# One register load per slot, a store two slots forward, and slot one-hots made by ScalarE in phase B

### What is the reference?

```python
edge_index = stack([src, dst])
h = maximum(layernorm(x), 0)
x = x + sage2(h, W_self0, W_neigh0, b0, W_self1, W_neigh1, b1)  # phases A, B: relu(h@W_self + mean_of_sources@W_neigh + b), twice
h = maximum(layernorm(x), 0)
x = x + segment_sum(h[src], dst, N)                             # phase C
h = maximum(layernorm(x), 0)
x = x + relu(segment_sum of h[src] @ weight[edge_type] + h @ self_loop_w.T)  # phase D
h = maximum(layernorm(x), 0)
x = x + segment_sum(h[src] * edge_weight[:, None], dst, N)      # phase E
```

### Which lines change?

Three things are changed. VectorE no longer loads the registers of a round at its start; each slot's `spreading` is followed by the load of one register (the chunk number of the slot four further on in phases with `relate`, of the next slot elsewhere). Phase E's store is issued with `(store, 2)` instead of `(store, 0)`. Phase B (`sage` without `bias`) now takes the `relate`/`placing` route of C and E, with four `place` buffers instead of two.

```diff
@@ -500,11 +500,12 @@
         sums = C * wide_d
         q = lambda name: f"{tag}_{name}"
         hot = sb(q("hot"), [128, NCH, C])
-        if chained:
+        by_act = chained or (sage and not bias)
+        if by_act:
             rel, apart = sb(q("rel"), [128, U, K]), sb(q("apart"), [128, 2, K, 128])
         else:
             behind = sb(q("behind"), [128, 128])
-        held = U if chained else 2
+        held = U if by_act else 2
         place = sb(q("place"), [128, held, K, 128])
         spread = sb(q("spread"), [128, 2, K, C, wide_d])
         agg = sb(q("agg"), [128, U, C, wide_d])
@@ -593,29 +594,26 @@
                 elif more and (u + ahead) % U == 0:
                     stage(r + (u + ahead) // U)
 
-        def steps(eng, stages, begin_round=None):
-
-            def round_of(n, i, more):
-                for u in range(U):
-                    m = None if n is None else n + u
-                    if begin_round and u == 0:
-                        begin_round(i * U if n is None else n)
-                    step(m, u, i, stages, more)
+        def steps(eng, stages):
+
+
 
             last = eng.value_load(iters[0:1, 0:1], min_val=NG, max_val=-(-SMAX // U))
-            for n in range(-max(s[1] for s in stages) // U * U, U, U):
-                round_of(n, n // U, True)
+            for n in range(-max(s[1] for s in stages), U):
+                step(n, n % U, n // U, stages, True)
             counted = [s[1] for s in stages if len(s) > 2]
             begin = 1
             if counted:
                 begin = (NPAIR - 1 - U - max(counted)) // U + 1
                 with eng.Fori(1, begin) as i:
-                    round_of(None, i, True)
-                for n in range(begin * U, NG * U, U):
-                    round_of(n, n // U, True)
+                    for u in range(U):
+                        step(None, u, i, stages, True)
+                for n in range(begin * U, NG * U):
+                    step(n, n % U, n // U, stages, True)
                 begin = NG
             with eng.Fori(begin, last) as i:
-                round_of(None, i, False)
+                for u in range(U):
+                    step(None, u, i, stages, False)
 
         def land(eng, sems, per_use, ahead):
 
@@ -822,12 +820,13 @@
             elif bias:
                 steps(act, [(activate, 1), (evacuate, 2), (store(act), 0)])
             elif sage:
-                steps(act, [(store(act), 0)])
+                steps(act, [(placing, 7), (store(act), 0)])
             else:
-                steps(act, [(placing, 7), *of_edges, (store(act), 0)])
-            if norm:
+                steps(act, [(placing, 7), *of_edges, (store(act), 2)])
+            if chained:
                 land(act, stored, 1, 2)
-                land(act, h_stored, 1, 0)
+                if norm:
+                    land(act, h_stored, 1, 0)
             elif not relational:
                 land(act, stored, n_out, 0)
 
@@ -835,28 +834,30 @@
         def _(dve):
             v = nc.vector
 
-            chunk_registers = [dve.alloc_register(q(f"chunk{k}")) for k in range(2 * U - 1 if chained else U)]
-            chunks = []
-
-            def load_chunks(n):
-
-                skip = max(0, -5 - n) if isinstance(n, int) else 0
-                wanted = chunk_registers[skip:]
-                chunks[:] = [None] * len(chunk_registers)
-                if wanted:
-                    dve.load(wanted, ids[0:1, 2, bass.ds(n + 5 + skip, len(wanted))])
-                    chunks[skip:] = [dve.snap(reg, min_val=0, max_val=T) for reg in wanted]
+            chunk_registers = [dve.alloc_register(q(f"chunk{k}")) for k in range(U)]
+
+            def load_chunk(n, u):
+
+                dve.load(chunk_registers[u], ids[0:1, 2, bass.ds(n, 1)])
+
+            def chunk_of(u):
+
+                return dve.snap(chunk_registers[u], min_val=0, max_val=T)
 
             def relate(n, u, r):
-                c0 = chunks[U - 1 + u]
+                if isinstance(n, int) and n < U:
+                    load_chunk(n, u)
+                c0 = chunk_of(u)
                 until(dve, placed[u], r)
                 v.tensor_scalar(rel[:, u, :], edges[:, bass.ds(c0, K), 1:2].rearrange("p k w -> p (k w)"), base[:, bass.ds(n, 1)], None, ALU.add).then_inc(related[u], 1)
 
             def spreading(n, u, r):
-                c0 = chunks[(u - 1) % U]
+                if isinstance(n, int) and n == 0 and not by_act:
+                    load_chunk(n, u)
+                c0 = chunk_of(u)
                 w, c = before(u, r, 2)
                 until(dve, summed[w], c)
-                if not chained:
+                if not by_act:
                     v.scalar_tensor_tensor(out=place[:, u % 2, :, :], in0=edges[:, bass.ds(c0, K), 1:2].to_broadcast([128, K, 128]), scalar=base[:, bass.ds(n, 1)],
                                            in1=behind[:, :].unsqueeze(1).to_broadcast([128, K, 128]), op0=ALU.add, op1=ALU.is_equal).then_inc(placed[u], 1)
                 if relational:
@@ -867,6 +868,10 @@
                 rows = far[:, bass.ds(c0, K), 0:wide_d].unsqueeze(2).to_broadcast([128, K, C, wide_d])
                 picks = hot[:, bass.ds(c0, K), :].unsqueeze(3).to_broadcast([128, K, C, wide_d])
                 v.tensor_tensor(spread[:, u % 2, :, :, :], rows, picks, ALU.mult).then_inc(spread_made[u], 1)
+                if by_act:
+                    load_chunk(n + U, u)
+                else:
+                    load_chunk(n + 1, (u + 1) % U)
 
             def edge_sum(g):
                 until(dve, landed, g + 1)
@@ -1040,15 +1045,15 @@
             else:
                 early, late = [], []
             if degrees:
-                steps(dve, [(add_up, 3), (clamp, 3), (add_own, 2), (invert, 3), (average, 3), (spreading, 5)], load_chunks)
+                steps(dve, [(add_up, 3), (clamp, 3), (add_own, 2), (invert, 3), (average, 3), (spreading, 5)])
             elif relational:
-                steps(dve, [(kinds, 14, "pair"), (add_up, 3), (choose, 10, "pair"), (mix, 1), (spreading, 5)], load_chunks)
+                steps(dve, [(kinds, 14, "pair"), (add_up, 3), (choose, 10, "pair"), (mix, 1), (spreading, 5)])
             elif norm:
-                steps(dve, [(relate, 8), *early, (centre, 2), (variance, 1), (add_up, 3), *late, (total, 3), (reciprocal, 0), (last, 0), (spreading, 5)], load_chunks)
+                steps(dve, [(relate, 8), *early, (centre, 2), (variance, 1), (add_up, 3), *late, (total, 3), (reciprocal, 0), (last, 0), (spreading, 5)])
             elif sage:
-                steps(dve, [(add_up, 3), (mix, 1), (average, 3), (add_own, 2), (spreading, 5)], load_chunks)
+                steps(dve, [(relate, 8), (add_up, 3), (mix, 1), (average, 3), (add_own, 2), (spreading, 5)])
             else:
-                steps(dve, [(relate, 8), *early, (add_up, 3), *late, (spreading, 5)], load_chunks)
+                steps(dve, [(relate, 8), *early, (add_up, 3), *late, (spreading, 5)])
 
 
 def load_weights(nc, io, keepers):
```

### What did one profiled run look like?

The page is one execution under the profiler, slowest core; times in us unless marked ns, Lnnn a source line. Parts: engine busy times, 40 slices in busy tenths (PEclk is TensorE's granted clock), DMA queues, the critical chain, the costliest instruction groups (busy, mean ns, idle before and its releaser), DMA issues. The chain is left out here.

```text
span 4950.7 us, 92674 instructions
## 1 busy us (share of the span) xinstructions
PE 3541.4 (72%) x16161; PEld 2546.7 (51%) x16161; DVE 3849.9 (78%) x9615; ACT 1459.0 (29%) x3623; POOL 3224.6 (65%) x2754
## 2 busy tenths in 40 slices
PE   5888888705999994666646666666999997466667
PEld 3444444404666663444424444445888886355555
DVE  6788888725898987999968888886888887466666
ACT  1222222101222220000015555553333331355545
POOL 2777777777777607777548888105888881677740
PEclk9677777757999998888878888888999999788889
DMA  1222222203444434555534444333444443233332
GB/s 39 91 91 91 90 88 89 70 2 100 141 141 141 138 118 123 154 154 154 149 85 122 120 121 120 103 107 83 122 123 122 122 122 110 73 101 103 102 90 93
DMA packets 536130, 533.21 MB, mean 108 GB/s; under 512 B 107762, under 2 KB 485618, under 8 KB 536052
## 3 DMA queue, kind: packets, MB, share of 16 engines
q1 hardware_dynamic: 255284, 252.16, 16.9%
q10 hardware_dynamic: 192960, 214.26, 12.6%
q0 software_dynamic: 87808, 66.01, 7.5%
HBM read 288.61 MB, written 243.43 MB: 107 GB/s over the span
## 5 line engine op out<-in xcount | busy, mean ns | idle before, releaser
L678 POOL DMA_INDIRECT far<-X,edges x784 | 908.8, 1159 | 437.4 <-issue 232.3
L678 POOL DMA_INDIRECT far<-Y,edges x784 | 913.7, 1165 | 402.5 <-issue 227.7
L678 POOL DMA_INDIRECT far<-H,edges x392 | 600.8, 1533 | 383.3 <-POOLq L47 264.2
L704 PE MATMUL B_ps_sum<-B_spread,B_place 128*128 128x256 f32 x1278 | 393.4, 454 | 267.4 <-DVE B_spread L869 129.8
L150 POOL DMA_INDIRECT placed_dst<-load,row x392 | 402.2, 1026 | 188.7 <-issue 119.2
L150 POOL DMA_INDIRECT placed_src<-load,row x392 | 397.5, 1014 | 119.6 <-issue 119.6
L704 PEld LDWEIGHTS B_ps_sum<-B_spread,B_place 128*128 128x128 f32 x1278 | 263.9, 221 | 396.9 <-DVE B_place L860 195.1
L704 PE MATMUL A_ps_sum<-A_spread,A_place 128*128 128x260 f32 x1278 | 333.3, 397 | 184.4 <-DVE A_spread L869 132.7
L349 DVE SCALAR_TENSOR_TENSOR junk<-iota,blk,acc 128x208 f32<-128x208 f32 x784 | 332.7, 425 | 162.2 <-PE acc L211 140.4
L702 PE MATMUL C_ps_sum<-C_xb,ident 128*128 128x256 f32 x418 | 174.2, 505 | 349.0 <-DVE C_spread L869 216.9
L704 PE MATMUL C_ps_sum<-C_spread,C_place 128*128 128x256 f32 x1254 | 376.2, 445 | 0.0
(11 more groups left out here) (250 smaller groups left out, 8265.0 us busy)
## 6 DMA issues: line engine op xcount, KB each, us to landing
D_hb<-H SPq DMA_DIRECT2D x216, 128.0 KB
E_xb<-X SPq DMA_DIRECT2D x216, 128.0 KB
A_hb<-S SPq DMA_DIRECT2D x213, 128.0 KB
B_hb<-S SPq DMA_DIRECT2D x213, 128.0 KB
D_xb<-X SPq DMA_DIRECT2D x213, 128.0 KB
B_xb<-in_x SPq DMA_DIRECT2D x212, 128.0 KB
C_xb<-X SPq DMA_DIRECT2D x212, 128.0 KB
Y<-A_made ACTq DMA_DIRECT2D x208, 128.0 KB
```

Of the source, the lines that this page charges most:

```text
L678: nc.gpsimd.indirect_dma_start(out=far[:, c, 0:D], out_offset=None, in_=io[rows_of][0:NB * BLK, :], in_offset=bass.IndirectOffsetOnAxis(ap ...
L704: mm = nc.tensor.matmul(p[:, 0:sums], place[:, u % held, k, :], spread[:, u % 2, k, :, :].rearrange("p c d -> p (c d)"), start=(k == 0 and ...
```

### How long did it take before?

| what | value |
|---|---|
| median of 3 runs | 4958.52 us (4950.54 to 4963.01) |
| the profiled execution's own time | 4952.54 us |
| its span | 4950.7 us |
| mean granted TensorE clock | 0.859 |
| DVE busy | 3849.9 us, 78% |
| PE busy | 3541.4 us, 72% |
| POOL busy | 3224.6 us, 65% |
| ACT busy | 1459.0 us, 29% |
| one spread on DVE, phases B to E | 945 to 954 ns |
| one gather on POOL | 1159 to 1165 ns from X or Y, 1533 ns from H |

### What did the forecast say?

VectorE was taken to bound phases B, C and mostly E, with the gathers close behind. Terms 55 + 5 + 75 + 20 = 155 us leave about 4805 of 4958.5 us; predicted 4808 us, range 4755 to 4880.

### Did it help?

The kernel now needs 2.8% less time.

| | before | after |
|---|---|---|
| median time | 4958.01 us | 4820.67 us (4816.93 to 4823.00, 4 runs) |
| ratio to before | | 0.9723, 95% interval 0.9707 to 0.9740 |
| span of the profiled execution | 4950.7 us | 4819.8 us |
| mean granted TensorE clock | 0.859 | 0.877 |

The account below looks back on a forecast made before the run.

Parts of the forecast that it names:

- 55 us for C: Phase C: VectorE binds throughout, so the idle time of register loads before each round (64.7 us) nearly vanishes, gaining 55 us.
- 5 for A and D together: Phases A and D: with four registers loaded per round, spreading the loads gains about 5 us together.
- 75 for E: Phase E: loads and store wait could give 154 us, but gathers ending at about 4774 us limit the gain to 75.
- 20 for B: Phase B: VectorE saves about 0.4 us per slot, but gathers end at about 2444 us, so only 20 us gained.
- The other side that the prediction named: All five phases: uncovered loads delay next instructions by 0.32 us or more; kernel near 4980 us; 3% slower by over 0.3%.

### Why was the prediction right in sum and wrong in its parts?

The forecast was 4808 us, in a range from 4755 to 4880; 4820.67 were measured, 137 less than before. That the sum held was luck, because four misses offset each other. It had 55 us for C, 5 for A and D together, 75 for E and 20 for B; in the profiled executions C went from 858.5 to 842.2 us, A from 726.3 to 682.6, E from 730.0 to 633.3, and B rose from 658.9 to 684.0.

**Main cause of the outcome: the register loads.** With them alone, B's one-hots and E's store left as they were, the kernel took 4767.6 us, 53 us less than with the whole change; with the other two parts alone it took 4948.1, 0.15% under before. One load took 0.307 us in place of 0.972 (four) or 1.626 (seven), close to the 0.32 us that I had estimated, and behind a spread of 0.95 us it costs next to nothing: the idle time before the first instruction of a round went from 64.6 to 0.1 us in C and from 82.9 to 6.7 in E. The other side that the prediction named, that a load behind each spread would hold back the next instruction, did not happen in A, C and E, and D kept its time. In B after the whole change 20.9 us of such idle time stand before `rel`, in 53 waits, about one a round. In 40 of the 54 gaps of over 0.05 us before `rel` the spread before it had itself just waited for gathers, so that the load and the loop's branch behind it were not covered.

The granted TensorE clock rose with the change in C (0.84 to 0.89) and in E (0.84 to 0.91), and stayed at 0.98 in A and 0.86 in B. So it isn't what made A shorter or B longer; no run held it fixed, and what it gave in C and E is not parted from the rest. With the loads alone it was 0.96 in B, but VectorE's waits for TensorE in B were only 2.8 us there and 12.7 after the whole change, 10 of the 48 us between the two.

**A and D, 5 us forecast, 45 measured: the idle time was taken from an incomplete row.** The step said that A and D "had four registers and give about 5 together". I took A's idle time from one group of its sums, 48 of the 211 instructions, with 11.5 us. The waits view of A before has all of them, 48.4 us in 51 waits, nearly one per round:

```profile
DVE A_agg L929 <- issue: 48.4, 51, 1.0
```

A is bound by VectorE there (its gathers ended at 1709 us, the phase at 1863), and after the change those waits are 0.5 us; so 43.7 us came out. Nothing of it came from D, at 839.7 and 838.2 us.

**C, 55 us forecast, 16 measured: the limit was named wrongly.** The step was that "C is bound by VectorE throughout". 64.6 us of issue idle went, but VectorE then waited 31.9 us for ScalarE's root before the edges' reciprocal, 20.5 us for its squares and 7.9 before the other reciprocal, against 5.6 us for those before. Giving C's store of x from ScalarE to SyncE, on top of the change, brought C from 842.2 to 778.7 us, and all those waits went. ScalarE is busy only 426 of C's 842 us, but for each of the two blocks that it stores per slot its queue also carries a register load (0.278 us), a wait and a DMA issue (0.34 us). These aren't counted as busy time. Its own waits say the same: from 2600 to 3200 us, inside C, it waited 124.3 us for VectorE's `C_st` before, and after the change for no engine at all (its largest wait, before and then after):

```profile
ACT C_st L778 <- DVE C_st L992: 124.3, 38, 3.8
```

```profile
ACT C_st L776 <- issue: 234.1, 78, 3.2
```

**E, 75 us forecast, 97 measured: the limit was right, one term mis-sized.** The gathers stop the gain as the step said: they end 558 us into the phase, and the phase ends 76 us later, where I had counted 8 rounds of 11 us or more, 91 to 106 us. The count of rounds was right, 33 slots being left, but their spreads followed each other every 2.10 us on average, 8.4 us a round. Half of the reasoning behind it was superfluous, though. The loads alone gave 100 us with the store still waited for (78.0 us), and the store alone 51; both gave 97. VectorE was ahead of the gathers either way, and the wait for the store turned into 85.5 us of waits for gathers.

**B, 20 us gain forecast, 25 loss measured: a wrong step.** The step took the gathers' end as fixed by GpSimd. (Its size was wrong too: 25 slots at 0.4 us make 10 us, not 20.) But the gathers depend on what VectorE does beside them: 580 us before, 561 with the loads alone, 616 with the whole change. A gather with no spread beside it took 0.96 us on average in B before, one that a spread began in took 1.37, and up to 2.12. The two run in step. While two gathers fit a slot (2.80 us with the loads alone), they get by with about 1.1 us each and 0.30 between them: this was so in 176 of 187 slots with the loads alone, in 113 of 187 before, where the longer slot at each round's start broke the step, and in 124 of 187 after. With the loads and the small `rel` operation alone, read by nobody, the slot stretched to 2.92 us, B took 30 us more and the gathers 27. How much ScalarE's new activations cost is open between nothing and some 15 us: added to the loads alone they made B 12 us longer, and a kernel that has them beside `rel` took 15 us more in B than the one with `rel` alone; but both profiled executions were 11 us longer than the next shorter one of their kernel, and the medians show 3 us at most. With ScalarE making the one-hots out of `rel` and VectorE still making its old ones as well, B took 681 us and the kernel 4804.1; taking those off VectorE, which is the whole change, then gained nothing in B (684) and left the kernel at 4820.7. As the trace reads, the shorter slot of 2.4 us no longer holds two gathers. In that state a gather that begins just ahead of a spread is held until after it, and the next one meets the next spread. This is phase B after the whole change:

```profile
2204.80 2.09 POOL L676 DMA_INDIRECT far<-Y,edges  x1 [0.30 <-issue]
2205.13 0.95 DVE L870 TENSOR_TENSOR B_spread<-far,B_hot 128x768 f32 x1
...
2207.20 2.09 POOL L676 DMA_INDIRECT far<-Y,edges  x1 [0.30 <-issue]
2207.52 0.95 DVE L870 TENSOR_TENSOR B_spread<-far,B_hot 128x768 f32 x1
```

One gather per slot of 2.39 us, until VectorE has used up what has landed and waits (109.4 us in all). 64 gathers of B took over 1.9 us, 36 before and 9 with the loads alone. That the running in step sets the gathers' time is borne out by the kernel with only `rel` added (24 us by the slot's 0.12 us, 27 measured); for the whole change it is argued from the trace and not shown, as no run moved the spread against the gathers without changing anything else. So it stays open how the 14 us between 602 and 616 us of gathers arise.

The Trainium skill, on the page "GPSIMD Engine Reference", section "8. Key points", says that GpSimd shares its SBUF interfaces with VectorE and contends with DVE instructions that run in a 2-port perf mode or have two SBUF inputs. The spread has two SBUF inputs, `far` and `hot`, and the trace agrees for it in that a gather that began during a spread was held: 1.24 us on average in B and 1.51 in A after the change, against 0.94 at the least. But it depends on the moment: in A after the change 94 gathers began 0.9 to 1.0 us ahead of a spread and took 0.95 us, while in B those that began 0.3 to 0.4 us ahead took 2.06. And it agrees less for other such instructions, as in phase A after, where a gather beside two of them was not held:

```profile
1401.43 0.94 POOL L676 DMA_INDIRECT far<-Y,edges  x1 [0.31 <-issue]
1401.49 0.43 DVE L951 TENSOR_TENSOR A_mean<-A_agg,dinv 128x256 f32<-128x256 f32 x1
...
1401.83 0.61 DVE L861 SCALAR_TENSOR_TENSOR A_place<-edges,base,A_behind 128x384 f32<-128x384 f32 x1
```

### What carries over to other kernels?

Spread small fixed costs such as register loads behind long instructions, one at a time: this alone made the kernel 3.8% faster, while moving work off VectorE in phase B, where the gathers stood close behind it, made it slower. Before counting on idle time, sum a wait over all shapes of an instruction, and count the queue work (loads, waits, DMA issues) of engines that look half idle: one store moved from ScalarE to SyncE was worth 63 us in a phase where ScalarE showed 51% busy. Measure each part of a combined change by itself: here two of three were worth nothing or less on top of the first (B's route cost 48 us, E's store gave nothing), and a sum that is right hid it.

### What did the runs show of the hardware that was not expected?

Gathers issued by GpSimd and a periodic sequence of VectorE instructions lock into step: two gathers per slot at slots of 2.80 and 2.92 us (1.09 to 1.22 us each and 0.30 between), one per slot of 2.39 us in stretches of the whole change (2.09 us each). With 0.12 us more in each VectorE slot the gathers took 27 us longer, and a VectorE with 0.61 us less work per slot did not finish the phase sooner (684.0 against 681.4 us). One register load on VectorE's queue took 0.307 us, four 0.972 and seven 1.626, and behind an instruction of 0.95 us that had nothing to wait for it cost no time.
